# Recommender tower: pair products of slabs 0 and 1 turned on TensorE, gathers paced, product slots added by DMA

**Profiler page.** The page is one execution under the profiler, slowest core; times in us unless marked ns, Lnnn a source line. Parts: engine busy times, 40 slices in busy tenths (PEclk is TensorE's granted clock), DMA queues, the critical chain, the costliest instruction groups (busy, mean ns, idle before and its releaser), DMA issues.

```text
span 290.6 us, 4017 instructions; the slowest of 8 cores (278.9 to 290.6 us)
## 1 busy us (share of the span) xinstructions
PE 241.5 (83%) x1008; PEld 188.0 (65%) x1008; DVE 222.2 (76%) x616; ACT 187.5 (65%) x629; POOL 224.6 (77%) x209
## 2 busy tenths in 40 slices
PE   7499709942808999998599979949999999999997
PEld 7376506631606887876378658728876688888885
DVE  0459408804419899999599999999899999769871
ACT  2248801560903799689647887748967977998642
POOL 4775860680823799999999999978999999999850
PEclk9659957995866999999979999988999999999999
DMA  5663761474498287016802640049500000000000
GB/s 131 142 173 47 89 87 53 46 81 85 117 150 95 52 82 103 5 30 95 122 17 35 85 87 2 22 73 84 81 0 0 3 0 1 1 2 1 0 2 0
DMA packets 11553, 16.59 MB, mean 57 GB/s; under 512 B 2153, under 2 KB 4730, under 8 KB 11530
## 3 DMA queue, kind: packets, MB, share of 16 engines
q1 hardware_dynamic: 10218, 15.22, 33.9%
q0 software_dynamic: 1024, 0.53, 2.0%
q10 hardware_dynamic: 288, 0.59, 0.9%
HBM read 15.41 MB, written 0.92 MB: 56 GB/s over the span
## 4 chain that ended last, share of the span: by engine, by line
PE 29%; DMA 23%; DVE 23%; SPq 10%; issue 9%; POOL 3%; ACT 2%; DVEq 0%; POOLq 0%
DVE prod L773 13%; DMA fields_scratch<-land 10%; DMA window_last<-fields_scratch 9%; PE mix L927 8%; PE mix L928 8%; PE mix L929 8%; SPq L461 6%; DVE pairs L719 5%; DMA land<-in_table,idx 4%; DVE pairs_lo L730 3%; SPq L451 3%; POOL land L494 2%; SPq L437 1%; PE mix L969 1%; ACT prod L598 1%
## 5 line engine op out<-in xcount | busy, mean ns | idle before, releaser
L598 ACT ACTIVATE prod<-mix,x 128x128 f32<-128x128 f32 x560 | 157.2, 391 | 54.7 <-PE mix L929 54.0
L927 PE MATMUL mix<-w_hi,cur_hi 128*128 128x512 f32 x256 | 108.3, 423 | 31.5 <-DVE prod L773 31.1
L773 DVE SCALAR_TENSOR_TENSOR prod<-mix,x,prod 128x128 f32<-128x128 f32 x464 | 127.3, 338 | 7.1 <-ACT prod L598 5.9
L928 PE MATMUL mix<-w_lo,cur_hi 128*128 128x512 f32 x256 | 103.0, 402 | 0.0
L929 PE MATMUL mix<-w_hi,cur_lo 128*128 128x512 f32 x256 | 102.6, 401 | 0.0
L927 PEld LDWEIGHTS mix<-w_hi,cur_hi 128*128 128x128 f32 x256 | 49.9, 195 | 52.9 <-DVE prod L773 40.8
L929 PEld LDWEIGHTS mix<-w_hi,cur_lo 128*128 128x128 f32 x256 | 49.8, 195 | 11.1
L928 PEld LDWEIGHTS mix<-w_lo,cur_hi 128*128 128x128 f32 x256 | 49.9, 195 | 10.5 <-issue 1.2
L510 POOL TENSOR_TENSOR part<-part,prod 128x512 f32<-128x512 f32 x43 | 55.5, 1292 | 0.7 <-ACT prod L598 0.6
L514 POOL TENSOR_TENSOR part<-part,prod 128x512 f32<-128x512 f32 x31 | 42.5, 1372 | 16.0 <-DVE prod L773 15.0
L719 DVE TENSOR_TENSOR pairs<-window,base 128x512 f32<-128x512 f32 x28 | 36.5, 1307 | 22.9 <-DMA window<-fields_scratch 22.9
(11 more groups left out here) (75 smaller groups left out, 144.9 us busy)
## 6 DMA issues: line engine op xcount, KB each, us to landing
window<-fields_scratch SPq DMA_DIRECT2D x28, 256.0 KB, 12.6
prod<-in_w SPq DMA_DIRECT2D x7, 256.0 KB, 8.2
base<-fields_scratch SPq DMA_DIRECT2D x7, 256.0 KB, 7.0
top<-in_top SPq DMA_DIRECT2D x2, 512.0 KB, 5.8
fields_scratch<-land SPq DMA_DIRECT2D x14, 64.0 KB
base_last<-fields_scratch SPq DMA_DIRECT2D x12, 64.0 KB
window_last<-fields_scratch SPq DMA_DIRECT2D x12, 64.0 KB
land<-in_table,idx POOLq DMA_INDIRECT x32, 5.3
```

Of the source, the lines that this page charges most:

```text
L598: op = nc.scalar.activation(prod[:, tile % PROD_TILES, i, cols], mix[(n * STEPS + s) % MIX_BANKS][:, cols], ACT.Copy, scale=x0[:, n, j, h: ...
L773: nc.vector.scalar_tensor_tensor(so_far, mix[(n * STEPS + s) % MIX_BANKS][:, cols], x0[:, n, j, h:h + 1], so_far, ALU.mult, ALU.add).then_ ...
L927: nc.tensor.matmul(bank[:], hi, w1_hi[:, cols], start=True, stop=False)
L928: nc.tensor.matmul(bank[:], hi, w1_lo[:, cols], start=False, stop=False)
```

**Starting point.**

| what | us |
|---|---|
| time, median of 3 runs | 293.07 (292.27 to 294.05) |
| profiled execution: slowest core (5), span | 290.6 |
| the other cores' spans | 278.9 to 288.8 |
| PE / DVE / ACT / POOL busy | 241.5 / 222.2 / 187.5 / 224.6 |

**Computes.**

```python
e = jnp.stack([tbl_f[ids[:, f]] for f in range(32)], axis=1)   # (1024, 32, 32)
outs, prev = [], e
for W in (filter_0, filter_1):          # (1, 32*32, 128), (1, 32*128, 128)
    z = jnp.einsum('bhd,bmd->bhmd', e, prev)
    b, h, m, d = z.shape
    cur = jax.nn.relu(jnp.einsum('bpd,pn->bnd', z.reshape(b, h * m, d), W[0]))
    prev = cur
    outs.append(cur)
z = jnp.sum(jnp.concatenate(outs, axis=1), axis=-1)             # (1024, 256)
h = jnp.concatenate([z, dense_ctx], axis=1)
h = jnp.maximum(h @ W_top1 + b_top1, 0.0)                       # 272 -> 512
h = jnp.maximum(h @ W_top2 + b_top2, 0.0)                       # 512 -> 256
return h @ W_top3
```

**Patch.**

- Gathers are paced: slab 0's four first, slab 1's four between stages of slab 0, six at layer-2 steps 1 to 11, then two a tile.
- Slabs 0 and 1 multiply field pairs on VectorE in the gathered layout, TensorE transposes the products, and ScalarE (or VectorE) copies them to SBUF. Slab 1 no longer goes through DRAM.
- Slabs 2 to 7 multiply windows as before, but the four full chunks enter one fp32 matmul each, not a split and three fp32r matmuls. The pair leads of slabs 3 to 7 are longer; `pairs` has two buffers.
- Per tile (all but the last two) one accumulating DMA from GpSimd's queue adds slots 2 and 3 onto slots 0 and 1 (128 x 1024 numbers); GpSimd then adds what is left and folds.
- W1 comes in four pieces, the first once the filter folds have landed, the others once slab 0 is gathered; inputs are packed into fewer transfers, and the dense network's weights are asked for after slab 5.
- The last two tiles' sums are split between GpSimd, VectorE and identity matmuls on TensorE.

The diff, cut to its core:

```diff
 ROLES = ["ADADADAD", "ADADAADA"] * 2
-FIRST_ROLES = ["ADADADAD"] * 3 + ["ADADAADA"]
+FIRST_ROLES = ["ADADAADA", "ADADADAD", "ADADADAD", "ADADAADA"]
 LAST_ROLES = ["ADADADAD", "ADADADAD", "ADADADDD", "ADADADAD"]
-LAST_ADDS = 1
 PROD_TILES = 4
 MAX_A = max(r.count("A") for r in FIRST_ROLES + ROLES + LAST_ROLES)
-EARLY_GATHERS = 4 * SLAB_GATHERS
+GATHER_AT = [1, 3, 5, 7, 9, 11]
+PACE = 2
 ALL_TILES = SLABS * TILES
 LAST_TILE = ALL_TILES - 1
+BY_DMA = ALL_TILES - 2
+HALF_SLOTS = 2
...
+def additions(tile):
+    products = len(a_steps(tile))
+    return products - HALF_SLOTS - 1 if tile < BY_DMA else products - 1
 def sums_before(tile):
-    return sum(len(a_steps(i)) - 1 for i in range(tile))
+    return sum(additions(i) for i in range(tile))
...
 LEAD = {
     "x0": [29],
-    "pairs": [51, 49, 45, 41, 35], "pairs high": [48, 46, 42, 36, 32], "pairs low": [33, 31, 27, 25, 23],
-    "layer 1": [26, 24, 20, 18, 16], "finish": [12], "low": [11], "sum": [-7],
+    "pairs": [60, 54, 48, 42, 36], "last high": [29], "last low": [26],
+    "layer 1": [26, 23, 20, 17, 15], "finish": [12], "low": [11], "sum": [-7],
 }
 EARLY_LEAD = {
-    1: LEAD | {"pairs": [25, 23, 21, 19, 17], "pairs high": [], "pairs low": [],
-               "layer 1": [17, 15, 14, 12, 11], "finish": [8], "low": [7], "sum": [-17]},
-    2: LEAD | {"pairs": [41, 39, 37, 35, 33], "pairs high": [34, 32, 30, 28, 26], "pairs low": [28, 26, 24, 22, 20],
-               "layer 1": [22, 20, 18, 16, 14]},
+    1: LEAD | {"x0": [27], "multiply": [27, 25, 23, 21, 19], "copy": [24, 22, 20, 18, 16],
+               "transpose": [22, 20, 18, 17, 15], "layer 1": [13, 12, 11, 10, 9], "finish": [7], "low": [6],
+               "sum": [-17], "pairs": [], "last high": [], "last low": []},
+    EARLY: LEAD | {"pairs": [42, 39, 36, 33, 29], "last high": [27], "last low": [25],
+                   "multiply": [], "copy": [], "transpose": []},
+    EARLY + 1: LEAD | {"pairs": [50, 46, 42, 40], "multiply": [], "copy": [], "transpose": []},
 }
+LATER_LEAD = LEAD | {"multiply": [], "copy": [], "transpose": []}
 FIRST_SUM_AT = 9
 SUM2_AT, FIRST_SUM2_AT = 26, 10
 ADD_AT, ADD_LAG = 3, 3
-WARM_UP = 28
+WARM_UP = [40, 4]
+MLP_AFTER = 5
...
-PAIRS_FIRST = 1
-W1_HIGH = [1, 1, 3, 5]
-W1_LOW = [0, 0, 3, 6]
-W1_LOW_BY_VECTOR = W1_LOW[-1]
-W1_LOW_AFTER = 13
+VECTOR_COPIES = [1, 3]
+W1_HIGH = [0, 2, 4, 6]
+W1_HIGH_AT = {0: 6, 2: 7}
+W1_LOW = [2, 4, 6]
+W1_LOW_AT = {1: [6], 3: [7]}
 W0_LAST_AT = 3
 W0_HIGH_AT, W0_LOW_AT = 8, 17
 MLP_EARLY = [2, 1, 1]
-W1_EARLY = 1
+W1_PIECES = 4
+PIECE_STEPS = TILE_STEPS // W1_PIECES
+SMALL = SLAB_ROWS + HALF_ROWS + HID1 // P + HID2 // P + HID2 // P
...
+def gathers_before(tile):
+    return min(EARLY * SLAB_GATHERS + len(GATHER_AT) + PACE * min(tile, TILES) + max(tile - TILES, 0), GATHERS)
...
-        scratch = nc.dram_tensor("fields_scratch", (2 * FIELDS, SLABS * COLS), F32, kind="Internal").ap()
+        scratch = nc.dram_tensor("fields_scratch", (SLABS, 2 * FIELDS, COLS), F32, kind="Internal").ap()
         ids_loaded = sem("ids_loaded")
...
+        def tiles_of(n, half):
+            return slice(half * HALF_TILES, (half + 1) * HALF_TILES) if n == 0 else slice(0, TILES)
+        def scale_of(n, j, h):
+            return x0_twice[:, n, j, h:h + 1] if n < EARLY else x0[:, n - EARLY, j, h:h + 1]
+        def x0_pairs(n, half, t):
+            tiles = tiles_of(n, half)
+            count = tiles.stop - tiles.start
+            first = (n * TILES + tiles.start) * 2 * FIELDS
+            row_of = [EARLY * TILES * 2 * FIELDS, P]
+            by_tiles = [2 * FIELDS, count]
+            if t < FULL:
+                one = bass.AP(x0_twice, first, [row_of, by_tiles, [1, FIELDS], [0, SHIFTS]])
+                other = bass.AP(x0_twice, first + SHIFTS * t, [row_of, by_tiles, [1, FIELDS], [1, SHIFTS]])
+                to = turning[:, tiles, t * P:(t + 1) * P].rearrange("p j (m s) -> p j m s", s=SHIFTS)
+            else:
+                one = bass.AP(x0_twice, first, [row_of, by_tiles, [1, LAST_FIELDS]])
+                other = bass.AP(x0_twice, first + LAST_FIELDS, [row_of, by_tiles, [1, LAST_FIELDS]])
+                to = turning[:, tiles, FULL * P:]
+            return to, one, other
...
                     sp.wait_ge(scratch_written[n + 1], 16 * 2)
                 for to, first in ((base_last, 0), (window_last, LAST_FIELDS)):
                     for block in range(BLOCKS):
                         sp.dma_start(to[block * FIELDS:(block + 1) * FIELDS, n // TWO % 2, :],
-                                     fields(n, first, two, [row, LAST_FIELDS])).then_inc(last_loaded[n], 16)
-            sp.wait_ge(gathered_half[0], 16 * HALF_GATHERS)
-            for k in range(W1_EARLY, TILE_STEPS):
-                cols = slice(k * STEP_COLS, (k + 1) * STEP_COLS)
-                sp.dma_start(w1_raw[:, cols], w1_in[:, cols]).then_inc(w1_loaded[k], 16)
-            sp.dma_start(fold_a[:, CHUNKS:, :], fold_a_in[:, CHUNKS:, :]).then_inc(last_fold_loaded, 16)
-            sp.dma_start(fold_b[:, CHUNKS:, :], fold_b_in[:, CHUNKS:, :]).then_inc(last_fold_loaded, 16)
-            for n in range(1, SLABS):
+                                     fields(n, first, [row, LAST_FIELDS], two)).then_inc(last_loaded[n], 16)
+            sp.dma_start(ids_sb[:], ids_t).then_inc(ids_loaded, 16)
+            sp.dma_start(folds[:], folds_in).then_inc(fold_loaded, 16)
+            sp.dma_start(tails[:], tails_in).then_inc(fold_loaded, 16)
+            sp.wait_ge(fold_loaded, 16 * 2)
+            read_w1(0)
+            sp.wait_ge(gathered_half[1], 16 * HALF_GATHERS)
+            for i in range(1, W1_PIECES):
+                read_w1(i)
+            sp.dma_start(last_folds[:], last_folds_in).then_inc(last_fold_loaded, 16)
+            sp.dma_start(small[:], small_in).then_inc(small_loaded, 16)
+            for n in range(EARLY, SLABS):
                 if has_last(n):
                     write_fields(n)
                 read_windows(n)
                 if has_last(n):
-                    if n >= WHOLE_SLABS:
+                    if n + 1 < SLABS:
                         write_fields(n + 1)
                     read_last(n)
-                if n == WHOLE_SLABS:
-                    sp.dma_start(ones[:], ones_in).then_inc(ones_loaded, 16)
+                if n == MLP_AFTER:
                     sp.dma_start(dense[:], dense_t).then_inc(mlp_loaded, 16)
                     sp.dma_start(top1[:], top1_in).then_inc(mlp_loaded, 16)
                     sp.dma_start(top1_d[:], top1_d_in).then_inc(mlp_loaded, 16)
                     sp.dma_start(top2[:], top2_in).then_inc(mlp_loaded, 16)
-                    sp.dma_start(top3[:], top3_in).then_inc(mlp_loaded, 16)
-                    sp.dma_start(bias1[:], bias1_in).then_inc(mlp_loaded, 16)
-                    sp.dma_start(bias2[:], bias2_in).then_inc(mlp_loaded, 16)
             sp.wait_ge(y_ready, 1)
             sp.dma_start(out, y_sb[:]).then_inc(stored, 16)
             sp.wait_ge(stored, 16)
...
-            def add_up(tile):
-                additions = len(a_steps(tile)) - 1
-                for i in range(additions):
-                    add_product(tile, i)
-                    if tile > 0 and i < 2:
-                        fold(tile - 1, i)
+            def add_slots(tile):
+                slots = prod[:, tile % PROD_TILES, 0:2 * HALF_SLOTS, :].rearrange("p a c -> p (a c)")
+                half = HALF_SLOTS * GROUP * UNITS
+                pool.wait_ge(prods_done, prods_before(tile) + 2 * HALF_SLOTS)
+                pool.wait_ge(macs_done, macs_before(tile + 1))
+                nc.gpsimd.dma_start(slots[:, 0:half], slots[:, half:], accum_op=ALU.add
+                                    ).then_inc(slots_added[tile % 2], 16)
+            def add_rest(tile):
+                mine = [prod[:, tile % PROD_TILES, a, :] for a in range(len(a_steps(tile)))]
+                total = part[:, tile % 2, :]
+                pool.wait_ge(slots_added[tile % 2], 16 * (tile // 2 + 1))
+                wait(pool, folds_done, 2 * (tile - 2) + 1)
+                nc.gpsimd.tensor_tensor(total, mine[0], mine[1], ALU.add).then_inc(sums_done, 1)
+                for i, more in enumerate(mine[2 * HALF_SLOTS:]):
+                    pool.wait_ge(prods_done, prods_before(tile) + 2 * HALF_SLOTS + i + 1)
+                    pool.wait_ge(sums_done, sums_before(tile) + i + 1)
+                    nc.gpsimd.tensor_tensor(total, total, more, ALU.add).then_inc(sums_done, 1)
+                for i in range(2):
+                    fold(tile, i)
...
-                add_up(tile)
-                if EARLY_GATHERS + tile < GATHERS:
-                    gather(EARLY_GATHERS + tile)
+            pool.wait_ge(multiplied, CHUNKS)
+            gather(SLAB_GATHERS)
+            pool.wait_ge(multiplied, HALVES * CHUNKS)
+            gather(SLAB_GATHERS + 1)
+            pool.wait_ge(transposed, HALVES * CHUNKS)
+            gather(SLAB_GATHERS + 2)
```

(196 more changed lines are left out.)

304 lines of the change are left out of this document (134 added, 170 removed).

**Effect.** New time over old: 0.8265, so faster.

The kernel after takes 241.91 us (median of 4 runs, 241.09 to 243.36), the kernel before 292.67 us beside it: ratio 0.8265, 95% interval 0.822 to 0.831, so 51 us less. The profiled execution of after has a span of 241.4 us on its slowest core, the other cores 237.3 to 239.6.

What follows compares the result with a forecast made beforehand. It took the kernel as starved by late windows until about 100 us, then bound by full VectorE, GpSimd and TensorE. Sum: 293 - 27 (start) - 16 (full regime) = 250 us, range 238 to 266 us.

Steps and rivals of the forecast that it cites:

- The start: Until about 100 us: slab 1 off DRAM and paced gathers give back 25 to 30 of 38.3 us of VectorE's window waits.
- The full regime: After about 100 us, VectorE, GpSimd and TensorE all full: the 180 us there shrink by 16 us, not 29.
- TensorE would bind: After 100 us: with VectorE and GpSimd relieved, TensorE alone sets the pace.
- its matmuls come closer: TensorE after 100 us: from 0.231 us a matmul to 0.21, shrinking the 180 us by 16 us.
- the 0.200 that the forecast leaned on: TensorE near the end of the kernel before: 25 matmuls in 5 us, 0.200 us each.
- One fp32 matmul for three fp32r ones: Layer-1 matmuls of full chunks: the replacement was to be no saving on TensorE.
- GpSimd and VectorE no longer bind: After 100 us: VectorE loses 29.3 us of low splits; GpSimd loses 77 us of additions, gains about 31 of DMA issues.
- The strongest way to the other side: Accumulating DMAs over 9 us each set the tiles' pace, kernel near 305 us; chance of slower by over 0.5%: 0.06.
- The tail: End of the kernel: moving it changes 1 us or so.

**Why the prediction was right, and where its reasons were not.**

**Main cause.** The largest single cause of the 51 us is the spacing of rows in the DRAM buffer through which the fields go. With the new spacing alone the kernel before went from 292.6 to 275.1 us; with the old spacing alone put back the kernel after went from 241.9 to 276.1 us (one run). The loss is larger in after because after sends 512 KB sums of products through the same DMA engines: with the old spacing five of them took 13.9 to 16.3 us on the chain that ended last, 28% of a span of 272.2 us, against a median of 5.1 us in after. The second cause is the pair of GpSimd's additions and the splits: with both put back into after, and the new spacing kept, it took 268.2 us (two runs). The prediction put nothing on the spacing, though the diff showed it.

**The start: right in size, wrong in cause.** Forecast were 25 to 30 us, out of 38.3 us that VectorE waits for windows, put down to slab 1's leaving DRAM and to paced gathers. After reaches layer-2 step 50 at 68 us, before at 100: 32 us. That the two numbers are close is luck. Slab 1 sent through DRAM again cost after only 6.5 us, as its windows then land in 5.7 us and not 12.6 as in before. The new spacing alone took all 38.3 us of window waits out of the kernel before, and that gave 17 us, not 38: it brought it from 50 to 70 steps in 100 us. So a wait in the traces was not worth its own length either. The rest of the start has more than one cause: after begins 90 steps in 100 us, 84 with slab 1 through DRAM, 90 with GpSimd's additions put back, 88 with the splits put back, but 76 with both. The pacing of the gathers was not tried alone. The step that failed is that it took the window waits as the price of the path through DRAM, when they were the price of slow packets (0.154 us each, 0.083 with the new spacing alone).

**The full regime: right in size (16 us forecast, 17 found), by a wrong term.** That TensorE would bind was right: from 100 to 125 us it is busy 25.00 of 25 us, VectorE and GpSimd 22.35 and 20.05. But the forecast let its matmuls come closer, from 0.231 to 0.21 us each. They did not. A timeline of TensorE in after (start us, us, line):

```profile
110.14 0.39 PE L986 MATMUL mix<-w_hi,cur_hi 128*128 128x512 f32 x1
110.36 0.39 PE L987 MATMUL mix<-w_lo,cur_hi 128*128 128x512 f32 x1
110.59 0.40 PE L988 MATMUL mix<-w_hi,cur_lo 128*128 128x512 f32 x1
110.83 0.39 PE L986 MATMUL mix<-w_hi,cur_hi 128*128 128x512 f32 x1
...
111.52 1.02 PE L965 MATMUL layer_ps<-pairs,w 128*128 128x512 f32 x2
111.98 0.80 PE L986 MATMUL mix<-w_hi,cur_hi 128*128 128x512 f32 x1
```

Starts stand 0.23 us apart, as in before's best stretch. That stretch, 100 to 125 us, was no average of before: from 100 to 275 us it made 683 matmuls, 0.256 us each, stops included. After took out the stops, not the pitch; that the two errors of the forecast, a pitch too short and stops left out, nearly cancel is luck again. Near the end of before the 0.200 that the forecast leaned on counts smaller matmuls too. In layer-2 steps behind 100 us: 0.867 us each in before, 0.867 in before with the new spacing, 0.779 in after, 0.844 with GpSimd's additions put back, 0.785 with the splits, 0.861 with both. So this part came from the additions and the splits together. The spacing had no share in it in before; in after, where the sums go by DMA, the old spacing put back made it 0.885 (core 5 of one execution).

**One fp32 matmul for three fp32r ones: no saving on TensorE.** Right, it even costs: 0.86 us in the chain of waits against 3 x 0.23 = 0.69, some 4 us over 24 chunks. With the three matmuls and the splits before them put back the kernel took 245.6 us, so what VectorE and ScalarE are spared is worth more than that.

**GpSimd and VectorE no longer bind.** Right. The forecast took 77 us from GpSimd and gave it 31, 46 less; its busy time fell by 60, from 224.6 to 164.4 us, as an issue took 0.93 us and its folds became shorter too. What the forecast left out is that the two engines' work is worth more together than one by one: GpSimd's additions put back alone cost 11.6 us, the splits alone 3.7, both together 26. Beside GpSimd's additions the 24 low splits took 33.7 us and not 21.4. By the Trainium skill, SBUF — State Buffer, section "SBUF: two separate sides", GpSimd and VectorE share a pair of SBUF ports that one of them locks for a whole instruction, also where a VectorE operation has two inputs in SBUF and GpSimd reads SBUF. The traces agree: a product of two SBUF tiles took 684 ns (median) beside a GpSimd that adds little and 1179 ns beside one that adds all the time.

**The strongest way to the other side.** DMA sums over 9 us each were to end the kernel near 305 us, a time that the forecast did not work out. They landed in 5.1 us (median), at a DMA share of 0.67 and 0.88 in the stretches from 60 to 80 and 80 to 100 us. The danger was real all the same: with the old row spacing five of the 30 took 13.9 to 16.3 us, and the kernel took 276.1 (one run).

**The tail.** Forecast at 1 us or so. The last layer-2 step began at 278.6 of 290.6 us before and at 229.3 of 241.4 after: 12 us in both, no gain.

**Why the spacing matters** is open. The Trainium skill, DMA: Bandwidth & Descriptors, section "Latency and other measured facts", has HBM copies that slow down at row pitches of large powers of two, from 207 GB/s at 512 KiB to 103 at 4 MiB, and gives channel aliasing as an unverified inference. No run here has such a pitch. Here a pitch of 16 KB against 2 KB for rows of 2 KB makes 0.15 us a packet instead of 0.085; a padded pitch was not tried, so power of two, page or channel are not told apart, nor reads from writes.

**What to carry to other kernels.**

- When a DMA lands late, take the time per packet from its queue's share before blaming the path or the queue, and look at the pitch of rows in the DRAM buffer: a layout with one slab's rows side by side costs nothing.
- A slow DRAM transfer can also hold up SBUF-to-SBUF DMAs that share the engines (16 us instead of 5), so fix it before moving work to DMA.
- Do not price a wait at its length: 38.3 us of waits taken out of the kernel before gave 17 us.
- The price of GpSimd additions of SBUF tiles includes what they do to VectorE operations with two SBUF inputs; undo both of two such changes together before judging either small.

**What the runs showed of the hardware that was not expected.**

- Rows 16 KB apart: 0.154 and 0.153 us a packet in two kernels; rows 2 KB apart: 0.083 and 0.086 in two others, the packets of each pair of layouts being the same in number and bytes.
- An accumulating DMA of 512 KB within SBUF landed in 5.1 us (median of 30) and cost GpSimd 0.93 us to issue, 30 times in 241 us, with TensorE at the full clock.
- TensorE's low clock went with the stops: mean granted clock of the eight cores 0.918 to 0.945 in before, 0.993 to 1.000 in after. From 40 to 100 us the slowest core of before had a clock of 0.77 and TensorE busy 37.3 of 60 us, so part of what a late window costs is paid in slow matmuls behind it: after a stop of 9.6 us that ended at 88.2 us they stood 0.43 us apart, from 93 us on 0.23.
